# Retention between two stacks: projections first, masked queries on GpSimd, scores two chunks ahead

### What is the reference?

```python
def _L0_attn_ref(x, Wq, Wk, Wv, Wo, gn_weight, gn_bias):     # 8 heads of 16 channels
    ...
    qT, kT, vT = (proj(Wq), proj(Wk), proj(Wv))
    def step(S, qkv_t):                                       # one step for each of 2048 tokens
        S = g * S + k_t[..., :, None] * v_t[..., None, :]
        y_t = jnp.einsum('bhde,bhd->bhe', S, q_t)
        return (S, y_t)
    ...
    mean = out.mean(axis=(1, 3), keepdims=True)               # over all tokens, per head
    var = out.var(axis=(1, 3), keepdims=True)
    out = (out - mean) * jax.lax.rsqrt(var + EPS)
    return (out.reshape(B, L, D) * gn_weight + gn_bias) @ Wo.T
```

### What does the change do?

The four groups are projected first, in turn into two pairs of PSUM banks, and the copies of all tokens are kept (QR, KR, KV, QD, KD take over buffers of the stacks, which are idle here). GpSimd makes the masked queries. QM, AM, RSB and YN have two buffers each, and so have the PSUM tiles of the scores and of the output. TensorE's order in a chunk is now: the chunk's addition to the state, the output, the scores of two chunks later, the transpose. Three of the four batch statistics are computed between chunks.

```diff
 GpSimd
             stack(0)
+            po.wait_ge(s_ret_in, 64)
+            for n in range(TPL):
+                if n % 4 == 0:
+                    po.wait_ge(s_rqe, 2 * (n // 4 + 1))
+                if n >= 2:
+                    po.wait_ge(s_ra, n - 1)
+                po.tensor_tensor(QM[:, n % 2, :, :], QR[:, n * P:(n + 1) * P].unsqueeze(1).to_broadcast([P, RH, P]), HM,
+                                 ALU.mult).then_inc(s_qm, 1)
             stack(1)
 ScalarE
             for r in range(NG):
+                qk, kv = (QA, VS) if r % 2 == 0 else (FB, TB)
                 ac.wait_ge(s_rq, r + 1)
...
-                for c in range(4):
-                    n = r * 4 + c
...
+            for n in range(TPL):
+                ac.wait_ge(s_ry, n + 1)
+                nc.scalar.activation(YN[:, n % 2, :], (FB[:, 0, 0:P] if n % 2 == 0 else QA[:, 1, 0:P]), ACT.Copy)\
+                    .then_inc(s_yn, 1)
+                ac.wait_ge(s_rtr, n + 1)
+                nc.scalar.activation(Y2[:, n * P:(n + 1) * P], QA[:, 0, 0:P], ACT.Copy).then_inc(s_yt, 1)
 VectorE
-                    nc.vector.tensor_tensor(QM, QR[:, c * P:(c + 1) * P].unsqueeze(1).to_broadcast([P, RH, P]), HM,
-                                            ALU.mult).then_inc(s_qm, 1)
...
+            def decayed(n):
+                ve.wait_ge(s_ra, n + 1)
+                if n >= 2:
+                    ve.wait_ge(s_ry, n - 1)
+                bank = TB if n % 2 == 0 else VS
+                nc.vector.tensor_tensor(AM[:, n % 2, :, :], bank[:, :, :], DA.rearrange("p (b a) n -> p b (a n)", b=2),
+                                        ALU.mult).then_inc(s_am, 1)
+            decayed(0)
+            for n in range(TPL):
+                ve.wait_ge(s_ru, n + 1)
+                ve.wait_ge(s_rss, n + 1)
+                nc.vector.scalar_tensor_tensor(out=RSS, in0=RSS, scalar=GN[:, 2:3], in1=FB[:, 1, 0:P],
+                                               op0=ALU.mult, op1=ALU.add).then_inc(s_rss, 1)
+                ve.wait_ge(s_rss, n + 2)
+                if n >= 1:
+                    ve.wait_ge(s_ry, n)
+                nc.vector.tensor_tensor(RSB[:, (n + 1) % 2, :], RSS, BDG, ALU.mult).then_inc(s_rsb, 1)
+                if n + 1 < TPL:
+                    decayed(n + 1)
+                if n % 4 == 1 and n > 4:
+                    g = n // 4 - 1
+                    ve.wait_ge(s_yt, 4 * (g + 1))
+                    nc.vector.bn_stats(BNS[:, 6 * g:6 * g + 6], Y2[:, g * GT:(g + 1) * GT]).then_inc(s_bns, 1)
 TensorE
+            def within(n):
+                pe.wait_ge(s_qm, n + 1)
+                if n >= 2:
+                    pe.wait_ge(s_am, n - 1)
+                bank = TB if n % 2 == 0 else VS
+                for b in range(2):
+                    last = mm(bank[:, b, :].rearrange("p (h k) -> p h k", k=P), KR[:, n * P:(n + 1) * P],
+                              QM[:, n % 2, 4 * b:4 * b + 4, :], start=True, stop=True)
+                last.then_inc(s_ra, 1)
+            pe.wait_ge(s_rqe, 2 * NG)
+            pe.wait_ge(s_rkve, NG)
+            within(0)
+            within(1)
+            for n in range(TPL):
...
+                pe.wait_ge(s_rss, n + 1)
+                mm(FB[:, 1, 0:P], KD[:, n, :], KV[:, n, P:2 * P], start=True, stop=True).then_inc(s_ru, 1)
+                yb = FB[:, 0, :] if n % 2 == 0 else QA[:, 1, :]
+                if n:
+                    pe.wait_ge(s_rsb, n)
+                if n >= 2:
+                    pe.wait_ge(s_yn, n - 1)
+                mm(yb[:, 0:P], QD[:, n * P:(n + 1) * P], RSB[:, n % 2, :], start=True, stop=False,
+                   skip_group_check=True)
+                pe.wait_ge(s_am, n + 1)
+                for h in range(RH):
+                    last = mm(yb[:, h * RD:(h + 1) * RD], AM[:, n % 2, h // 4, (h % 4) * P:(h % 4 + 1) * P],
+                              KV[:, n, P + h * RD:P + (h + 1) * RD], start=False, stop=(h == RH - 1),
+                              skip_group_check=True)
+                last.then_inc(s_ry, 1)
+                if n + 2 < TPL:
+                    within(n + 2)
+                pe.wait_ge(s_yn, n + 1)
+                if n:
+                    pe.wait_ge(s_yt, n)
+                nc.tensor.transpose(QA[:, 0, 0:P], YN[:, n % 2, :], IDF).then_inc(s_rtr, 1)
```

More of the change, by code:

```diff
@@ L130, in build_macaron @@
         B16, BDG = BLK[:, 0, :], BLK[:, 1, :]
[L131 to L136, removed]
+        QNF = QN[:, :, :, :].rearrange("p a b n -> p (a b n)")
+        QR, KR = QNF[:, 0:NTOK], QNF[:, NTOK:2 * NTOK]
+        QD = QT[:, :, :, :].rearrange("p a b n -> p (a b n)")
+        KD = Z[:, :, :].rearrange("p a n -> p (a n)").rearrange("p (a n) -> p a n", n=P)
+        KV = V4[:, 0:2, :, :].rearrange("p a b n -> p (a b n)").rearrange("p (a n) -> p a n", n=2 * P)
+        QM = V4[:, 2, :, :].rearrange("p (i b) (a n) -> p i (b a) n", i=2, n=P)
+        AM = V4[:, 3, :, :].rearrange("p (i b) n -> p i b n", i=2)
+        PTF = PT[:, :, :, :].rearrange("p a b n -> p (a b n)").rearrange("p (a n) -> p a n", n=P)
+        RSS, RSB, YN = PTF[:, 0, :], PTF[:, 1:3, :], PTF[:, 3:5, :]
         s_x_in, s_c_in, s_gn_in = sem("s_x_in"), sem("s_c_in"), sem("s_gn_in")
@@ L167, in build_macaron @@
         s_gy, s_ro, s_rox, s_fin_ps, s_fin = sem("s_gy"), sem("s_ro"), sem("s_rox"), sem("s_fin_ps"), sem("s_fin")
+        s_bns = sem("s_bns")
         s_out_done, s_dchain, s_achain = sem("s_out_done"), sem("s_dchain"), sem("s_achain")
@@ L552, in _ @@
             for r in range(NG):
+                qk, kv = (QA, VS) if r % 2 == 0 else (FB, TB)
                 ac.wait_ge(s_rq, r + 1)
[L554 to L557, removed]
+                nc.scalar.activation(QR[:, r * GT:(r + 1) * GT], qk[:, 0, :], ACT.Copy).then_inc(s_rqe, 1)
+                nc.scalar.activation(KR[:, r * GT:(r + 1) * GT], qk[:, 1, :], ACT.Copy).then_inc(s_rqe, 1)
                 ac.wait_ge(s_rkv, r + 1)
-                nc.scalar.activation(KV.rearrange("p (b a) n -> p b (a n)", b=2), VS[:, :, :], ACT.Copy)\
-                    .then_inc(s_rkve, 1)
-                for c in range(4):
-                    n = r * 4 + c
[L563 to L566, removed]
+                nc.scalar.activation(KV[:, 4 * r:4 * r + 4, :].rearrange("p (b a) n -> p b (a n)", b=2), kv[:, :, :],
+                                     ACT.Copy).then_inc(s_rkve, 1)
+            for n in range(TPL):
[4 more added lines that the diff above has]
+                nc.scalar.activation(Y2[:, n * P:(n + 1) * P], QA[:, 0, 0:P], ACT.Copy).then_inc(s_yt, 1)
             ac.wait_ge(s_gs4, 1)
@@ L734, in _ @@
             ln_dve(ve, 1, False)
-            nc.vector.memset(V4[:, 0, 2, 0:2 * P], 0.0).then_inc(s_rss, 1)
+            nc.vector.memset(PTF[:, 0:2, :], 0.0).then_inc(s_rss, 1)
             ve.wait_ge(s_ret_in, 64)
@@ L738, in _ @@
             for r in range(NG):
-                ve.wait_ge(s_rqe, 2 * (r + 1))
-                nc.vector.tensor_tensor(QD.rearrange("p (a n) -> p a n", a=4), QR.rearrange("p (a n) -> p a n", a=4),
+                ve.wait_ge(s_rqe, 2 * r + 1)
+                nc.vector.tensor_tensor(QD[:, r * GT:(r + 1) * GT].rearrange("p (a n) -> p a n", a=4),
+                                        QR[:, r * GT:(r + 1) * GT].rearrange("p (a n) -> p a n", a=4),
                                         DQ.unsqueeze(1).to_broadcast([P, 4, P]), ALU.mult).then_inc(s_rqd, 1)
                 ve.wait_ge(s_rkve, r + 1)
[L743 to L748, removed]
-                    nc.vector.tensor_tensor(QM, QR[:, c * P:(c + 1) * P].unsqueeze(1).to_broadcast([P, RH, P]), HM,
-                                            ALU.mult).then_inc(s_qm, 1)
[L751 to L760, removed]
+                nc.vector.tensor_tensor(KD[:, 4 * r:4 * r + 4, :], KV[:, 4 * r:4 * r + 4, 0:P],
+                                        DK.unsqueeze(1).to_broadcast([P, 4, P]), ALU.mult).then_inc(s_rkd, 1)
             chain = [0]
@@ L766, in link @@
                 ve.wait_ge(s_dchain, chain[0])
-            for g in range(NG):
-                link(nc.vector.bn_stats(BNS[:, 6 * g:6 * g + 6], Y2[:, g * GT:(g + 1) * GT]))
+            def decayed(n):
[21 more added lines that the diff above has]
+                    nc.vector.bn_stats(BNS[:, 6 * g:6 * g + 6], Y2[:, g * GT:(g + 1) * GT]).then_inc(s_bns, 1)
+            ve.wait_ge(s_yt, TPL)
+            nc.vector.bn_stats(BNS[:, 18:24], Y2[:, 3 * GT:4 * GT]).then_inc(s_bns, 1)
+            ve.wait_ge(s_bns, NG)
             nc.vector.bn_aggr(RST[:, 0:2], BNS[:, 0:24]).then_inc(s_gs1, 1)
@@ L1052, in _ @@
                 yr = Y[:, r * GT:(r + 1) * GT]
[L1053 to L1058, removed]
+                qk, kv = (QA, VS) if r % 2 == 0 else (FB, TB)
+                if r >= 2:
+                    pe.wait_ge(s_rqe, 2 * (r - 1))
+                    pe.wait_ge(s_rkve, r - 1)
@@ L1059, in _ @@
+                mm(qk[:, 0, :], RWT[:, 0, :], yr, start=True, stop=True)
```

(13 more changed lines are left out.)

### What does the profiler show before the change?

How to read it: one execution, slowest core, us unless ns; L and a number is a source line. 1 busy time by engine, 2 the same in 40 slices (tenths; PEclk the granted TensorE clock), 3 DMA queues, 4 the chain that set the end, 5 groups by cost and what they waited for, 6 DMA issues and landing times.

```text
span 3793.7 us, 129350 instructions
## 1 busy us (share of the span) xinstructions
PE 3497.9 (92%) x51660; PEld 1888.3 (50%) x51660; DVE 2843.3 (75%) x6058; ACT 2380.7 (63%) x4153; POOL 2295.1 (60%) x2171
## 2 busy tenths in 40 slices
PE   3799999999999999999676899999999999999997
PEld 2355555545545545555343455555545545545553
DVE  1788878878878878886324888878878878878884
ACT  1567766766756766766202567667667666766674
POOL 0677667657667667664001767666767666766761
PEclk6899999999999999999766999999999999999998
DMA  5000000000000000000100000000001001001000
GB/s 182 10 14 22 22 15 23 20 15 23 20 15 23 20 16 23 21 11 19 35 0 2 12 13 23 22 15 23 22 14 34 12 14 34 12 15 33 13 5 12
DMA packets 50170, 83.76 MB, mean 22 GB/s; under 512 B 7168, under 2 KB 37120, under 8 KB 47232
## 3 DMA queue, kind: packets, MB, share of 16 engines
q1 hardware_dynamic: 49536, 75.05, 6.3%
HBM read 67.69 MB, written 7.34 MB: 20 GB/s over the span
## 4 chain that ended last, share of the span: by engine, by line
PE 81%; issue 10%; DVE 3%; ACT 3%; POOL 1%; DMA 1%; SPq 0%; DVEq 0%; ACTq 0%; POOLq 0%
PE VS L869 18%; PE QA L809 17%; PE TB L828 10%; PE TB L893 7%; PE VS L916 7%; PE TB L852 6%; PE FB L942 3%; PE FB L943 3%; PE FB L951 3%; PE VS L907 2%; ACT KT L448 2%; PE TB L836 1%; PE FB L927 1%; PE FB L932 1%; DMA KT<-in_w_out 1%
## 5 line engine op out<-in xcount | busy, mean ns | idle before, releaser
L330 POOL TENSOR_TENSOR QN<-T 128x512 f32<-128x512 f32 x768 | 979.2, 1275 | 668.0 <-DVE T L595 668.0
L337 POOL TENSOR_TENSOR QN<-QN,RR 128x512 f32<-128x512 f32 x768 | 800.7, 1043 | 316.0 <-DVE RR L616 316.0
L809 PE MATMUL QA<-WQ,Y 128*128 128x512 f32 x1536 | 807.8, 624 | 67.9 <-DVE T L595 25.0
L869 PE MATMUL VS<-MW,Y 128*32 128x512 f32 x6144 | 738.7, 598 | 3.5 <-DVE Z L668 3.5
L434 ACT ACTIVATE SQ<-QA 128x512 f32<-128x512 f32 x768 | 458.7, 597 | 291.4 <-PE QA L809 256.1
L595 DVE TENSOR_TENSOR T<-QA,TAB 128x256 f32<-128x256 f32 x1536 | 571.7, 413 | 4.6 <-issue 4.6
L590 DVE TENSOR_TENSOR T<-QA,TAB 128x512 f32<-128x512 f32 x768 | 523.1, 681 | 47.7 <-issue 20.9
L454 ACT ACTIVATE V<-VS 128x512 f32<-128x512 f32 x768 | 461.2, 600 | 90.9 <-PE VS L869 90.3
L622 DVE TENSOR_TENSOR Y<-TB,Y 64x128 f32<-64x128 f32 x384 | 110.9, 289 | 521.0 <-PE TB L836 518.3
L603 DVE TENSOR_REDUCE SSQ<-SQ 128x8 f32<-128x512 f32 x768 | 487.3, 676 | 0.0
L893 PEld LDWEIGHTS TB<-CST,QN 128*128 128x128 f32 x3072 | 363.1, 142 | 223.1 <-issue 186.4
(11 more groups left out here) (154 smaller groups left out, 4307.2 us busy)
## 6 DMA issues: line engine op xcount, KB each, us to landing
TAB<-in_tables SPq DMA_DIRECT2D x192, 128.0 KB, 2.1
WQ<-in_w_qk SPq DMA_DIRECT2D x48, 256.0 KB, 3.3
MW<-m_dram SPq DMA_DIRECT2D x12, 1024.0 KB, 5.5
m_dram<-QN SPq DMA_DIRECT2D x6, 1024.0 KB, 4.9
W1R<-in_w SPq DMA_DIRECT2D x12, 341.0 KB, 3.4
KT<-in_w_vt SPq DMA_DIRECT2D x6, 512.0 KB, 5.8
KT<-in_w_out SPq DMA_DIRECT2D x6, 512.0 KB, 6.6
W<-in_w SPq DMA_DIRECT2D x12, 192.0 KB, 2.4
```

The costliest lines, as they stand in the source:

```text
L330: po.tensor_tensor(QN[:, n % 2, k, :], T1[:, k, :], T2[:, k, :], ALU.add).then_inc(s_add, 1)
L337: po.tensor_tensor(heads(QN[:, m % 2, k, :]), heads(QN[:, m % 2, k, :]), RR[:, m % 2, 8 * k:8 * k + 8].unsqueeze(2).to_broadcast([P, 8, DH ...
L809: mm(QA[:, k % 2, :], Y[:, j * P:(j + 1) * P], WQ[:, k, :], start=True, stop=True).then_inc(s_qk, 1)
L869: last = mm(VS[32 * q:32 * q + 32, w % 2, :], Y[:, a:a + WIN], MW[:, q, :], start=True, stop=True, tile_position=(0, 32 * q), skip_group_c ...
```

### What were the times without the change?

| what | us |
|---|---|
| median of three runs | 3785.5 (3777.61 to 3786.74) |
| the profiled execution's own time | 3795.51 |
| its span | 3793.7 |
| TensorE busy in the span | 3497.9 (92%) |
| VectorE, ScalarE, GpSimd busy | 2843.3, 2380.7, 2295.1 |
| the four batch statistics that follow the last chunk (L769) | 2.87 |
| from 1886 to 1896 us: TensorE busy, granted clock | 8.74 of 10, at 0.50 |
| from 2006 to 2016 us: the same | 7.09 of 10, at 0.67 |

### What was expected?

A serial chain of TensorE and VectorE waits bounds the retention; at full clock 70.5 + 17.5 + 4 = 92 us against 189.5 saves 97.5, statistics some 2 more: 3688 us. Half clock gives 3755, mixtures between; slow GpSimd masks about 3810 (3%).

### Did it help?

The edit saved 2.5% of the run time.

The changed kernel takes 3687.39 us (median of four runs, 3686.16 to 3693.17) against 3784.68 us before: a ratio of 0.9749, 95% interval 0.9732 to 0.9766. The profiled execution took 3686.52 us, its span is 3684.7 us.

The account below looks back on a forecast made before the run.

Parts of the forecast that it names:

- The gaps also cost clock: Retention between the stacks: TensorE's gaps lower its clock; a chunk's scores take 1.96 us at full clock, 3.78 at half.
- TensorE should run almost without gaps: Retention after the change: other engines' work per chunk is shorter than TensorE's, so it has few gaps and holds full clock.
- The sum of the stretch, 92 us: Retention after the change at full clock: chunks 70.5, projections 17.5, filling and draining 4; 92 us against 189.5.
- TensorE's work of a chunk: Retention chunk at full clock: scores 1.96, outputs 1.96, three short operations about 0.5; 4.4 us, 70.5 for 16.
- Filling and draining: Start and end of the retention's pipeline after the change: 4 us.
- the projections: Start of the retention, all groups ahead: about 3.6 us a group, 3 for half clock at the start; 17.5 us.
- The stretch before, 189.5 us: Retention between the stacks in the old kernel, 1847.02 to 2036.50 us: a serial chain, 9 to 11 us a chunk.
- the batch statistics: Three of four batch statistics move inside the retention, saving some 2 us more.
- VectorE at about 2.1 us a chunk: VectorE's work per retention chunk after the change: decay 1.23 us and two short state steps, shorter than TensorE's work.
- two short steps of the state: Part of VectorE's retention chunk, counted with the 1.23 us decay in about 2.1 us.
- off VectorE: Retention: masked queries move from VectorE to GpSimd, at 2.1 to 2.6 us a chunk, shorter than TensorE's work.
- The way to slower, GpSimd's masks at 12 us a chunk: Retention: GpSimd's broadcast-read masked queries run several times slower and pace chunks at 12 us; about 3810 us, chance 3%.

### Why was the prediction right, and where its steps were off?

The whole was forecast at 3688 us and measured at 3687.39. The agreement is closer than its steps were: two terms were off by 8 and 11 us, in opposite directions. Added up as it stands, its sum saves 99.5 us and gives 3686; 2 us were then rounded away. That they cancelled to within 1 us is luck.

**The main cause.** The retention between the stacks had been a chain in which TensorE waited twice in each chunk for VectorE, 1.4 to 1.7 us for masked queries and about 0.9 to 1.1 us for the decayed scores. The change computes the scores two chunks ahead and the masks ahead of them, so both waits vanish, and with them the half clock. Compared with an execution of the kernel before near its median, the stretch fell by 95 us, from 178.6 to 83.8: 46 us of idle time, and 49 us because the same 448 matmul records take 81.6 us in place of 130.7. Not all of the 49 is clock: at the full clock a chunk of the old kernel had TensorE busy for 4.97 us, and one of the changed kernel takes 4.06, since without waits a product starts before the span of the one ahead has ended. That is about 14 us in 16 chunks. So, as an estimate, about 35 of the 95 us are clock and 60 are waits. With only the look-ahead taken out of the changed kernel, the time rose from 3687.39 to 3754.67 us and the granted clock of the stretch fell from 0.97 to 0.69. With only the masks made ahead of their use in the old kernel, by GpSimd, it took 3755.57 us, ratio 0.9920 (0.9895 to 0.9944). By the lengths of the stretch, masks made ahead are worth 27 us of the 95, the projections first with the second buffers 10 (which the whole times don't show, 3755.57 us without them and 3754.67 with them), and the look-ahead 58.

**"The gaps also cost clock": right, and shown by itself.** With products that nobody reads put into the gaps of the old kernel, and every wait left as it was, the kernel took 3758.33 us against 3784.47, ratio 0.9929 (0.9902 to 0.9957), and a chunk 7.48 us, where most had taken 9.3 or 11.2 and those at or near the full clock 7.45 to 7.8. The Trainium skill, page TensorE: Matmul & The Clock Gate, section HAM oscillation — how this bites in real kernels, describes bursts of matmuls that start at 1.2 GHz again after each DMA wait, and advises an order of work in which TensorE stays busy. This trace agrees in kind, with waits for VectorE that are shorter than that page's: scores took 3.78 us after gaps of 1.4 to 1.7 us in the old kernel and 1.96 us in the changed one. The gap just ahead doesn't decide it alone, as scores behind a group's projections and a gap of 3.0 us took 1.95 us in the old kernel's second profile.

**"TensorE should run almost without gaps": right.** Of 84.0 us, TensorE was busy 81.6.

**The sum of the stretch, 92 us: 8.2 too much.** The term mis-sized most is TensorE's work of a chunk, put at 4.4 us. It added spans of rows, and the span of a row runs on while the next products have started: the scores' row says 1.96 us, but the next product starts 1.72 to 1.80 us after it. A chunk takes 4.06 us, 5.5 us less over 16. Filling and draining took 1.8 us where 4 were put, and the projections 17.05 where 17.5 were.

**The stretch before, 189.5 us: 10.9 too long for a typical execution.** The profiled execution had taken 3795.51 us, 10.8 above the median, and this was not taken off. A second profile of the unchanged kernel, of an execution of 3786.91 us, showed 178.6 us. From there the sum is 178.6 - 83.8 = 94.8 us, and 2.2 us for the batch statistics moved in between the chunks (four behind the last chunk took 2.88 us, the one that is left 0.69): 97.0, against 97.3 of the medians. That this fits to 0.3 us is chance in part, as the time outside the stretch differs by up to 14 us among the eight profiles.

**"VectorE at about 2.1 us a chunk": wrong, without effect.** It was 3.4 us. The state's block-diagonal product (RSB), 0.29 us in the old kernel, took up to 1.9 us while GpSimd made masks (1.83 in that chunk, 1.45 in the mean). The decayed scores of the next chunk were ready at 1876.73 us and used at 1877.47, so 0.7 us of room was left. The count of "two short steps of the state" had taken both at the length they have with GpSimd idle. This row is the one to watch: as an estimate, a GpSimd instruction a third longer would have made TensorE wait, which no run tried.

**Moving the masks "off VectorE": not what pays.** With VectorE making the masks three chunks ahead, the kernel took 3692.14 us, ratio 0.9746 (0.9725 to 0.9768) against 0.9749 (0.9732 to 0.9766). What pays is that they are made early: with GpSimd making them ahead of their use, and nothing else changed, the old kernel took 3755.57 us, 29 less.

**The projections first alone: no gain.** The prediction counted them as part of the sum at the full clock and gave them no gain of their own. Alone on the old kernel they left the time at 3784.59 us, ratio 0.9998 (0.9987 to 1.0009): 14.7 us saved at the group starts, 14.1 us lost in the chunks. Some 3.5 of these are waits for masks that the group starts had held. For the rest the trace shows that in the old kernel's second profile the chunk behind each group's projections, which are work without gaps, took 7.45 to 7.79 us, and that with the projections ahead only the first did (7.59), and the others 9.3 or 11.2.

**The way to slower, GpSimd's masks at 12 us a chunk, didn't come.** They took 2.39 us each, within the 2.1 to 2.6 that was read from the rows.

### What carries over to other kernels?

Where TensorE waits one to two microseconds several times in a short stage, count the stage twice: once for the gaps and the overlap that they cost, and once for the matmuls that run at 1.2 GHz because of them; here about 60 and 35 us of 95. Busy time at a lower mean clock isn't all clock: compare one chunk at the full clock in both kernels. A reorder that moves a gapless piece out of the chain may show none of its local gain. Before a stretch of one profile is put into a sum, set the profiled execution's own time against the median; here it was 10.8 us above it, and the stretch 10.9 us longer than in another execution, all of it in longer matmuls at the same waits.

### What did the runs show of the hardware?

A VectorE product of 128x128 f32 with both inputs in SBUF took 1.83 us beside a GpSimd product of 128x1024 that also reads SBUF, and ended just after it (1875.60 and 1875.45 us); without GpSimd it took 0.29 us. The VectorE instructions beside it with an input from PSUM didn't stretch: 348 and 1213 ns with GpSimd at work, 347 and 1218 without. The Trainium skill, page SBUF — State Buffer, section SBUF: two separate sides, says that of such a pair the one that starts first holds the shared ports for its whole instruction, and the other "fully blocks"; this trace agrees, as GpSimd had started at 1873.10 us and VectorE at 1873.77.

The half clock came with gaps of 0.4 to 1.7 us; none in the chunks was longer. Without the look-ahead, the stretch had gaps of 0.87 (or 0.46) and 0.37 us a chunk and a granted clock of 0.69 in the mean; with gaps of 0.66 and 0.23 us, in the old kernel filled with products, it was 0.93; with none, in the changed kernel, 0.97. At the same waits and the same code, the kernel before had its slow heads' products (3.60 us, not 1.96) in seven chunks of one execution and in four of another.
